# Batch 0 multiplied by base and identity while w2 loads, its rank-8 part added later, in a one-core adaptive-layer kernel

## The chip, the cores and the metric

The kernel runs on one core of one Trainium2 chip. The metric is the device time of one execution in microseconds (us). TensorE (PE) multiplies, PEld is its loading of the stationary operand, VectorE is DVE, ScalarE is ACT, GpSimd is POOL, and SyncE (SP) issues most of the transfers.

## The reference

The inputs are `x` of 8 batches with 1024 tokens and 512 features, and a condition of 8 rows with 512 features. For each batch a layer is made from the condition, applied to x, and the result goes through an 8-bit linear layer.

```
ae = layernorm(cond) * ln_g + ln_b
h = gelu(ae @ w1 + b1)
xw = h @ w2 + b2                      # w2: 512 x 8192, split into x_a and x_b: (8, 512, 8) each
layer = base_layer + einsum('bdr,bkr->bdk', x_a, x_b)
y = x + einsum('btc,bco->bto', x, layer)
x_scale = 448 / max|y| over all of y  (fp8 e4m3 quantisation of y and of weight)
out = x + bfloat16(fp8(y) @ fp8(weight).T * scales + bias)
```

All 8 layers are base_layer plus a part of rank 8. The maximum over all of y stands between the two large products.

## The kernel before

**Places.** `y` in SBUF holds x of each batch first, then y (features on partitions, in KC = 4 chunks of 128, T = 1024 tokens in two halves of N = 512). The 16 slices of w2 (1 MB each) use the same space before x comes: two slices in each batch's place, `w2_slice(n)` in `y[n // 2]`.

**The factors.** The condition goes through DVE, PE and ACT (layer norm, transpose L753, product with w1 L760, Gelu L374) into `h_spread`, L512. PE multiplies each pair of w2 slices with it ("product n", L781, 16 matmul records, n = 0 to 7; L789 adds b2 once for each side). The first four products give the factors a, the last four b. ACT copies them out of PSUM (`keep_product`, L380), `finish_factors` (L768) spreads them to `a_stack` and `b_stack`, which ACT (L425, L432) and DVE (L527) split into a high and a low part of type fp32r. `own_rows` (L533) masks the rows of one batch into `a_own`.

**The layer of a batch.** `layer` (L813) multiplies `a_own` by `b_stack` into PSUM; DVE adds `base_sb` (`sum_layer`, L548; for batch 0's first chunks L639), into whose diagonal POOL has added the identity (L350), so that x itself comes with the product; ACT makes `layer_hi` (L408; L435, L437) and DVE `layer_lo` (L555; L645). x is split in the same way by `split_x`: ACT `part_hi` (L390) and DVE `part_lo` (L538).

**The product.** `x_layer` (L835) does one half of a batch: for each of 4 output chunks and 4 input chunks three matmuls (hi*hi, hi*lo, lo*hi), 48 in all, 96 for a batch. After the first half of batch b stands `layer(b + 1)`. `keep_y` (ACT, L400) takes y out of PSUM in two granules g for each half, `max_y` (DVE, L581) takes their maximum. Batch 0 is written out, 1 to 6 run in hardware loops of two, 7 stands apart. `keep_clock` (L799) is 8 matmuls behind `layer(0)` whose result nothing reads.

**Queues.** One SP queue issues the loads in this order: condition, w1, four small vectors, b2, w2 slices 0 to 15 (each from the fifth on waits for the slice four before it), x of batch 0 first half, base, x of batch 0 second half, x of batch 1, w, x of batches 2 to 7. The ffn weight is scaled in `weight_scale` (L596 to L603) in DVE's batch 0, and rounded into `w_q` (L653 to L659) behind it.

Of the kernel before, what the change touches and what calls it, by code (L numbers as in the profile page):

```python
# [7 lines left out]
RANK = 8  # L8
P = 128
# [35 lines left out]
def adaln_ffn(nc, x, cond, base, w1, b1, w2, b2, ln_g, ln_b, w, bias, out):  # L45
# [6 lines left out]
    with ctx:  # L52
# [8 lines left out]

        y = sb("y", [P, B, KC, T], f32)
# [18 lines left out]
        cond_sb = y[0:B, LAST, 2, 0:D]  # L81


        early = ExitStack()
        with early:


            h_spread = sb("h_spread", [P, KC, PER_TILE, QUAD], f32, early)
            b2_sb = sb("b2_sb", [RANK, SIDES, D], f32, early)


            spread_b2 = sb("spread_b2", [RANK, RANK, B], f32, early)
            spread_rows = sb("spread_rows", [P, STACKS, P // QUAD, PER_STACK, RANK], f32, early)
            ae = sb("ae", [B, D], f32, early)
            bands = sb("bands", [P, P // QUAD, STACKS, PER_STACK], f32, early)

            ln_stats = sb("ln_stats", [B, nc.vector.BN_STATS_DIM], f32, early)
            ln_mv = sb("ln_mv", [B, nc.vector.BN_AGGR_DIM], f32, early)
            ln_s = sb("ln_s", [B, 3], f32, early)
            ae_t = sb("ae_t", [P, KC, B], f32, early)  # L100
            h_t = sb("h_t", [P, KC, B], f32, early)
# [28 lines left out]
        ps_t, ps_h = ps[:, 0, :], ps[:, 1, :]  # L130
        PRODUCT_BANK = 4
        FACTOR_BANK = (6, 2)
# [11 lines left out]
        x0_in = sem("x0_in")  # L144
        resid_in = [sem(f"resid_in{n}") for n in range(len(ADDED_HERE))]
# [9 lines left out]
        ae_t_ready = sem("ae_t_ready")  # L155
        h_sum = sem("h_sum")
# [8 lines left out]
        base_ready = sem("base_ready")  # L165
        own_ready = sem("own_ready")
# [41 lines left out]
        def w2_slice(n):  # L208

            return y[:, n // 2, 2 * (n % 2):2 * (n % 2) + 2, :].rearrange("p a (k n) -> p (a k) n", n=N)  # L210
# [30 lines left out]
        def _(sp):  # L241
            sp.dma_start(cond_sb, cond).then_inc(cond_in, 16)
            sp.dma_start(w1_sb, w1).then_inc(w1_in, 16)
# [4 lines left out]
            for n in range(4):  # L248
                sp.dma_start(w2_slice(n), w2_from(n)).then_inc(w2_in[n], 16)  # L249
            for n in range(4, SLICES):  # L250

                sp.wait_ge(w2_in[n % 4], 16 * (n // 4))
                if n == SLICES - 2:

                    sp.wait_ge(spread_ready, 1)
                sp.dma_start(w2_slice(n), w2_from(n)).then_inc(w2_in[n % 4], 16)

            sp.wait_ge(w2_used, 1)
            sp.dma_start(y[:, 0, :, 0:N], x[0, :, :, 0:N]).then_inc(x_in[0], 16)

            sp.dma_start(base_sb[:, :, :], base).then_inc(base_in, 16)
            sp.dma_start(y[:, 0, :, N:T], x[0, :, :, N:T]).then_inc(x0_in, 16)

            def load_x(b, par, before):

                sp.wait_ge(w2_used, b + 1)
                if before is not None:

                    sp.wait_ge(x_in[par], before)
                sp.dma_start(y[:, b, :, :], x[b]).then_inc(x_in[par], 16)  # L270

            load_x(1, 1, None)

            sp.wait_ge(w2_used, PAIRS)
            sp.dma_start(w_stage, w).then_inc(w_in, 16)
# [40 lines left out]
        def _(pool):  # L316
# [3 lines left out]
            pool.memset(bands[:, :, :, :], 1.0).then_inc(consts, 1)  # L320
# [4 lines left out]
                               pattern=[[-1, P]], channel_multiplier=1).then_inc(consts, 1)  # L325
            pool.memset(h_spread[:, :, :, :], 0.0).then_inc(spread_zero, 1)

            pool.affine_select(out=bands[:, :, :, :], in_=bands[:, :, :, :], compare_op=ALU.is_ge, fill=0.0,
# [3 lines left out]
            pool.affine_select(out=bands[:, :, :, :], in_=bands[:, :, :, :], compare_op=ALU.is_ge, fill=0.0,  # L332
# [14 lines left out]

            pool.wait_ge(base_in, 16)
            for k in range(KC):
                last = pool.tensor_tensor(base_sb[:, k, P * k:P * (k + 1)], base_sb[:, k, P * k:P * (k + 1)],  # L350
                                          ident[:, :], ALU.add)
            last.then_inc(base_ready, 1)
# [13 lines left out]
        def _(act):  # L366
# [3 lines left out]

            for m in range(KC):

                act.wait_ge(h_sum, KC)
                act.activation(h_t[:, m, :], ps_h[:, B * m:B * (m + 1)], ACT.Gelu,  # L374
                               bias=b1_col[:, m:m + 1]).then_inc(h_ready, 1)
# [6 lines left out]
            def split_x(b, h, par):  # L382
# [3 lines left out]
                if isinstance(b, int) and b == 0 and h == 1:  # L386
                    act.wait_ge(x0_in, 16)
# [15 lines left out]
            def split_layer(b, g):  # L403
                act.wait_ge(layer_summed, 2 * b + g + 1)
                if not (isinstance(b, int) and b == 0):

                    act.wait_ge(y_mm, 4 * b - 1 + g)
# [13 lines left out]

            keep_product(0)
# [4 lines left out]
            split_x(0, 0, 0)  # L427
# [5 lines left out]

            act.wait_ge(first_summed, 1)
            act.activation(layer_hi[:, :, 0:P], layer_sum[0][:, :, 0:P], ACT.Copy).then_inc(first_hi_ready, 1)  # L435
            act.wait_ge(layer_summed, 1)
            act.activation(layer_hi[:, :, P:2 * P], layer_sum[0][:, :, P:2 * P], ACT.Copy).then_inc(layer_hi_ready, 1)  # L437
            split_layer(0, 1)
            batch(0, 0)
# [3 lines left out]
            with act.Fori(0, (B - 2) // 2) as i:  # L443
                batch(2 * i + 1, 1)
                batch(2 * i + 2, 0)
# [528 lines left out]
```

## Time and profile before

| | us |
|---|---|
| median of 3 runs | 311.65 (311.59 to 313.95) |
| the profiled execution, whole | 311.75 |
| its span in the trace | 309.7 |
| PE busy | 280.4 (91%) |
| DVE busy | 181.8 (59%) |
| ACT busy | 131.5 (42%) |
| POOL busy | 33.8 (11%) |

The page's second part cuts the span into 40 slices of 7.74 us and gives the busy share of each engine in tenths, the granted clock of PE and what the transfers moved. The chain of waits follows the last instruction back through whatever released it. PE is 78% of that chain and the transfers are 15%; nearly all of the latter lie in the first 51 us.

### The profile page before, as it was taken

What the parts mean: (1) busy time and instruction counts of PE and PEld (TensorE: products, weight loads), DVE (VectorE), ACT (ScalarE), POOL (GpSimd) and SP (SyncE); (2) the same over time, 40 slices, a digit from 0 to 9 for tenths busy, and PEclk for the clock granted to TensorE, in tenths of its full rate; (3) what the DMA queues carried; (4) which work ended last, traced back from release to release, by engine and by line L of the source; (5) the groups of instructions that cost most, each with busy time, mean ns of one, the idle gap of its engine ahead of it and who ended that gap; (6) DMA issues with size and microseconds to landing.
All of it is one profiled execution on the core that took longest, in us unless ns stands there. A gap on an engine that the chain in (4) does not pass through costs nothing.

```text
span 309.7 us, 3357 instructions
## 1 busy us (share of the span) xinstructions
PE 280.4 (91%) x1297; PEld 194.9 (63%) x1303; DVE 181.8 (59%) x172; ACT 131.5 (42%) x116; POOL 33.8 (11%) x40
## 2 busy tenths in 40 slices
PE   0289966999999999999999999999999999999990
PEld 0282311688888888888888888888888544444440
DVE  2100031886796755746747738728733896999662
ACT  3000103434544515525424434433521679766661
POOL 1300000300000000000000000000000037992000
PEclk9999976999999999999999999999999999999996
DMA  6999999999949994000000000000295859999997
GB/s 202 422 424 423 422 415 398 439 423 430 430 129 469 389 288 139 0 0 0 0 0 0 0 0 0 0 0 0 93 364 222 306 144 234 276 260 261 383 421 293
DMA packets 11514, 70.46 MB, mean 227 GB/s; under 512 B 1760, under 2 KB 1760, under 8 KB 7024
## 3 DMA queue, kind: packets, MB, share of 16 engines
q1 hardware_dynamic: 9200, 61.93, 50.8%
q0 software_dynamic: 2304, 8.39, 11.7%
q8 instruction: 7, 0.11, 0.1%
q14 instruction: 3, 0.02, 0.0%
HBM read 53.53 MB, written 25.17 MB: 254 GB/s over the span
## 4 chain that ended last, share of the span: by engine, by line
PE 78%; DMA 15%; DVE 2%; SPq 1%; ACT 1%; issue 1%; DVEq 0%
PE ps L835 56%; PE ps L878 18%; DMA y<-in_w 10%; DMA y<-in_x 4%; PE ps L813 3%; DVE part_lo L538 1%; PE ps L865 1%; ACT part_hi L390 1%; PE ps L799 1%; SPq L246 1%; DVE resid_b L702 0%; ACT y L464 0%; SPq L249 0%; DVE b_stack L527 0%; DVE tile_max L570 0%
## 5 line engine op out<-in xcount | busy, mean ns | idle before, releaser
L835 PE MATMUL ps<-part_hi,layer_hi 128*128 128x512 f32 x256 | 99.8, 390 | 0.0
L835 PE MATMUL ps<-part_lo,layer_hi 128*128 128x512 f32 x256 | 99.7, 389 | 0.0
L835 PE MATMUL ps<-part_hi,layer_lo 128*128 128x512 f32 x256 | 99.6, 389 | 0.0
L581 DVE TENSOR_REDUCE tile_max<-y (+1 forms) x31 | 37.7, 1216 | 47.3 <-ACT y L400 47.3
L878 PE MATMUL ps<-y,w_q 128*128 128x512 bf16 x250 | 57.7, 387 | 0.5
L835 PEld LDWEIGHTS ps<-part_hi,layer_hi 128*128 128x128 f32 x256 | 48.1, 188 | 10.3 <-issue 0.4
L835 PEld LDWEIGHTS ps<-part_hi,layer_lo 128*128 128x128 f32 x256 | 48.1, 188 | 10.1
L835 PEld LDWEIGHTS ps<-part_lo,layer_hi 128*128 128x128 f32 x256 | 48.1, 188 | 9.6
L390 ACT ACTIVATE part_hi<-y 128x2048 fp32r (+1 forms) x16 | 30.6, 1914 | 43.7 <-PE ps L835 31.4
L878 PEld LDWEIGHTS ps<-y,w_q 128*128 128x128 bf16 x256 | 24.2, 96 | 33.7 <-DVE y L691 0.7
L538 DVE TENSOR_TENSOR part_lo<-y,part_hi 128x2048 fp32r<-128x2048 f32 x16 | 36.6, 2287 | 12.2 <-ACT part_hi L390 11.8
L400 ACT ACTIVATE y<-ps 128x1024 f32 (+1 forms) x31 | 31.4, 1014 | 20.2 <-PE ps L835 20.2
L464 ACT ACTIVATE y<-ps,bias_col,sc 128x1024 bf16<-128x1024 f32 (+1 forms) x29 | 33.4, 1181 | 11.9 <-PE ps L878 11.9
L408 ACT ACTIVATE layer_hi<-layer_sum 128x1024 fp32r<-128x1024 f32 x15 | 15.9, 1062 | 50.4 <-PE ps L835 48.5
L555 DVE TENSOR_TENSOR layer_lo<-layer_sum,layer_hi 128x1024 fp32r<-128x1024 f32 x15 | 18.3, 1222 | 14.5 <-ACT layer_hi L408 14.5
L781 PE MATMUL ps<-y,h_spread 128*32 128x512 f32 x128 | 20.6, 792 | 5.6 <-DMA y<-in_w 4.3
L362 POOL DMA_DIRECT2D out<-first_ffn x4 | 5.4, 1347 | 183.7 <-ACT first_ffn L464 183.7
L362 POOL DMA_DIRECT2D out<-y x12 | 20.9, 1873 | 1.9 <-ACT y L464 1.9
L691 DVE TENSOR_SCALAR y<-y 128x2048 int32<-128x2048 int16 (+3 forms) x16 | 19.3, 1227 | 2.8 <-ACT y L453 2.4
L548 DVE TENSOR_TENSOR layer_sum<-ps,base_sb 128x1024 f32<-128x1024 f32 x15 | 17.6, 1215 | 0.0
L781 PEld LDWEIGHTS ps<-y,h_spread 128*32 128x32 f32 x128 | 4.6, 135 | 19.7 <-issue 17.5
L683 DVE TENSOR_SCALAR y<-y,sc 128x2048 f32<-128x2048 f32 (+3 forms) x10 | 13.9, 1386 | 0.0
(83 smaller groups left out, 128.4 us busy)
## 6 DMA issues: line engine op xcount, KB each, us to landing
y<-in_w SPq DMA_DIRECT2D x18, 1024.0 KB, 9.9
y<-in_x SPq DMA_DIRECT2D x7, 2048.0 KB, 9.7
out<-y POOLq DMA_DIRECT2D x12, 512.0 KB, 7.9
resid_a<-in_x SPq DMA_DIRECT2D x4, 1024.0 KB, 6.1
resid_b<-in_x SPq DMA_DIRECT2D x4, 1024.0 KB, 7.7
out<-resid_a SPq DMA_DIRECT2D x8, 512.0 KB, 8.8
out<-resid_b SPq DMA_DIRECT2D x7, 512.0 KB, 6.1
y<-in_x SPq DMA_DIRECT2D x2, 1024.0 KB, 15.3
```

The costliest lines, as they stand in the source:

```text
L362: pool.dma_start(out[t, :, j, :], ffn(t)[:, j, :], accum_op=ALU.add).then_inc(added_by_dma, 16)
L390: act.activation(part_hi[h][:, :, :], y[:, b, :, N * h:N * (h + 1)], ACT.Copy).then_inc(x_hi, 1)
L400: act.activation(y[:, b, 2 * g:2 * g + 2, N * h:N * (h + 1)], ps[:, bank:bank + 2, :], ACT.Copy, scale=KEPT_DOWN).then_inc(y_kept, 1)
L464: act.activation(ffn(t)[:, j, cols], ps[:, 2 * j:2 * j + 2, :].rearrange("p a n -> p (a n)")[:, cols], ACT.Identity, bias=bias_col[:, j:j ...
L538: dve.tensor_tensor(part_lo[h][:, :, :], y[:, b, :, N * h:N * (h + 1)], part_hi[h][:, :, :].bitcast(f32), ALU.subtract).then_inc(x_lo, 1)
L548: dve.tensor_tensor(layer_sum[g][:, :, :], sum_banks(bank), base_sb[:, :, D // 2 * g:D // 2 * (g + 1)], ALU.add).then_inc(layer_summed, 1)
L555: dve.tensor_tensor(layer_lo[:, :, D // 2 * g:D // 2 * (g + 1)], layer_sum[g][:, :, :], layer_hi[:, :, D // 2 * g:D // 2 * (g + 1)].bitcas ...
L581: dve.tensor_reduce(tile_max[:, at:at + 1] if isinstance(b, int) else tile_max[:, bass.ds(at, 1)], src, AX.XY, ALU.max, apply_absolute_val ...
L691: dve.tensor_scalar(at.bitcast(i32), high_half(at), HALF_AND_MORE, TO_STEPS_OF_16, ALU.add, ALU.add)\
L781: last = pe.matmul(ps[QUAD * tile:QUAD * (tile + 1), PRODUCT_BANK + side, :], h_spread[:, chunk, r, :], w2_slice(2 * n + tile % 2)[:, chun ...
L835: last = pe.matmul(ps[:, first_bank + c, :], w_part, x_part[h][:, k, :], start=(k == 0 and w_part is w_hi and x_part is part_hi), stop=(k ...
L878: return pe.matmul(ps[:, 2 * j + h, :], w_q[:, k, P * j:P * (j + 1)], q(t, k, h), start=start, stop=stop)
```

## The change

The names below are those of the changed kernel. Nothing is changed behind the y part (the maximum, the ffn and the stores).

**Loads.** Base and the first half of x of batch 0 stand behind the condition, ahead of w1; the second half stands behind w2's slice 1. w2's slices lie one batch further on, so that `y[0]` is free for x. Behind w2's last slice come x of batch 1 in two halves, w (once product 6 is done) and the rest of x.

**Batch 0, first half.** ACT and DVE split base and x of batch 0 at the start. PE does the first half as 48 matmuls with base alone, in four groups of 12 between the steps of the condition. The ones on the diagonal come last, because POOL must add the identity first and ACT and DVE split those blocks again. w1's product is four matmuls that use four quarters of the array and four that add the quarters up, in place of 16.

**Batch 0, second half.** Its 48 matmuls (`second_half`) and the products alternate. Between them come `turn_across` (batch 0's factors a as stationary operand), `ranks(h)` (x times a for the half h, 12 matmuls each) and behind b's factors `add_lowrank(h)` (4 matmuls each) with batch 0's own rows of a inside. For half 1 the low-rank part adds into the open PSUM banks; for half 0, already kept in y, it is made inside batch 1's first half, and DVE adds it with `scalar_tensor_tensor`.

**Batch 1.** `layer(1)` follows the factors; the split of the first half of x of batch 1 stands on ACT behind b's factors, and on DVE between `layer_sum` and `layer_lo` of batch 1. `keep_clock` is gone. DVE takes the weight's maximum in batch 1 and scales in front of batch 2, in which it also takes batch 0's four maxima. Batch 2 is written out, and the loops hold batches 3 to 6.

```diff
@@ sync
             sp.dma_start(cond_sb, cond).then_inc(cond_in, 16)
+            sp.dma_start(base_sb[:, :, :], base).then_inc(base_in, 16)
+            sp.dma_start(y[:, 0, :, 0:N], x[0, :, :, 0:N]).then_inc(x_in[0], 16)
             sp.dma_start(w1_sb, w1).then_inc(w1_in, 16)
...
                 sp.dma_start(w2_slice(n), w2_from(n)).then_inc(w2_in[n % 4], 16)
+                if n == 1:
+                    sp.dma_start(y[:, 0, :, N:T], x[0, :, :, N:T]).then_inc(x0_in, 16)
             sp.wait_ge(w2_used, 1)
+            sp.dma_start(y[:, 1, :, 0:N], x[1, :, :, 0:N]).then_inc(x_in[1], 16)
+            sp.dma_start(y[:, 1, :, N:T], x[1, :, :, N:T]).then_inc(x1_in, 16)
@@ vector
+            def add_lowrank():
+                dve.wait_ge(lowrank_mm, 2)
+                for g in range(2):
+                    at = y[:, 0, 2 * g:2 * g + 2, 0:N]
+                    dve.scalar_tensor_tensor(at, ps[:, 2 * g:2 * g + 2, :], KEPT_DOWN, at, ALU.mult, ALU.add)\
+                        .then_inc(lowrank_added, 1)
...
             def batch(b, par, last=False):
                 if not last:
                     own_rows(b + 1)
                 split_x(b, 1)
-                if isinstance(b, int) and b == 0:
-                    weight_scale()
+                if isinstance(b, int) and b == 1:
+                    add_lowrank()
+                    weight_max()
+                if isinstance(b, int) and b == 2:
+                    dve.wait_ge(lowrank_added, 2)
+                    for h in range(2):
+                        for g in range(2):
+                            max_y(0, h, g)
@@ tensor
+            def ranks(h):
+                pe.wait_ge(across_kept, 1)
+                for k in range(KC):
+                    for j, x_part in ((0, part_hi), (0, part_lo), (1, part_hi)):
+                        last = pe.matmul(ps[:, RANKS_BANK + h, :], across[:, k, j, :], x_part[h][:, k, :],
+                                         start=(k == 0 and j == 0 and x_part is part_hi), stop=(k == KC - 1 and j == 1))
+                last.then_inc(ranks_mm, 1)
...
+            for n in range(PER_TILE):
+                product(n)
+
+            pe.wait_ge(x_lo, 2)
+            second_half(0)
+            finish_factors(0)
+            product(4)
+            second_half(1)
+            turn_across()
+            product(5)
+            second_half(2)
+            ranks(0)
+            product(6)
+            ranks(1)
+            product(7)
+            second_half(3, range(2))
+
+            pe.wait_ge(ranks_ready, HALVES)
             finish_factors(1)
-            def keep_clock(count, bank, stationary, moving):
+            second_half(3, range(2, KC))
...
-            layer(0, 4)
-            keep_clock(8, 0, b_stack[:, 0, 0:P], b_stack[:, 0, :])
-            pe.wait_ge(stack_lo, STACKS)
-            batch(0, 0)
-            with pe.Fori(0, (B - 2) // 2) as i:
-                batch(2 * i + 1, 1)
-                batch(2 * i + 2, 0)
+            layer(1, 4)
+            pe.wait_ge(ranks_ready, HALVES)
+            add_lowrank(1)
+            def add_lowrank_first():
+                pe.wait_ge(y_kept, 4)
+                add_lowrank(0)
+            batch(1, 1, between=add_lowrank_first)
+            batch(2, 0)
+            with pe.Fori(0, (B - 4) // 2) as i:
+                batch(2 * i + 3, 1)
+                batch(2 * i + 4, 0)
```

On PE, from the last w2 product to the first product with a batch's own layer, the kernel before has these rows (L781 is a w2 product, L768 the factors, L813 the layer, L799 the filler, L835 the product with x).

```order
L781 MATMUL ps<-y,h_spread 32x512 [waits w2_in3,w2_in2]
L781 MATMUL ps<-y,h_spread 32x512 x7
L768 MATMUL ps<-layer_sum,spread_rows 128x512 [waits product_kept]
L768 MATMUL ps<-layer_sum,spread_rows 128x512
L813 MATMUL ps<-b_stack,a_own 128x256 [waits own_ready,stack_lo]
L813 MATMUL ps<-b_stack,a_own 128x256 x7
L799 MATMUL ps<-b_stack 128x512 x8
L835 MATMUL ps<-part_hi,layer_hi 128x512 [waits first_lo_ready,x_lo,stack_lo]
```

In the changed kernel the same place reads as follows from the factors on (L931 the factors, L881 `second_half`, L1032 the layer, L990 `add_lowrank`, L1056 the product of batch 1).

```order
L931 MATMUL ps<-layer_sum,spread_rows 128x512 [waits product_kept,ranks_ready]
L931 MATMUL ps<-layer_sum,spread_rows 128x512
L881 MATMUL ps<-part_hi,layer_hi 128x512
L881 MATMUL ps<-part_lo,layer_hi 128x512
L881 MATMUL ps<-part_hi,layer_lo 128x512
...
L1032 MATMUL ps<-b_stack,a_own 128x256 [waits stack_lo,own_ready]
L1032 MATMUL ps<-b_stack,a_own 128x256 x3
L1032 MATMUL ps<-b_stack,a_own 128x256 [waits stack_lo]
L1032 MATMUL ps<-b_stack,a_own 128x256 x3
L990 MATMUL ps<-token_ranks,b_stack 128x512 [waits ranks_ready]
L990 MATMUL ps<-token_ranks,b_stack 128x512 x3
L1056 MATMUL ps<-part_hi,layer_hi 128x512 [waits first_lo_ready,x_lo]
```

Six matmuls of `second_half` and four of `add_lowrank` stand where only the layer and the filler stood, and the filler is gone.

On DVE at the same place the kernel before splits x first (L538), then b's factors (L527), and then makes the layer (L639 sum, L645 low part).

```order
L538 TENSOR_TENSOR part_lo<-y,part_hi 128x2048 [waits x_hi]
L527 TENSOR_TENSOR b_stack<-ps,b_stack 64x512 [waits stack_hi] x2
L639 TENSOR_TENSOR layer_sum<-ps,base_sb 128x4x128 [waits layer_mm,base_ready]
L639 TENSOR_TENSOR layer_sum<-ps,base_sb 128x4x128
L645 TENSOR_TENSOR layer_lo<-layer_sum,layer_hi 128x4x128 [waits first_hi_ready]
L645 TENSOR_TENSOR layer_lo<-layer_sum,layer_hi 128x4x128 [waits layer_hi_ready]
L548 TENSOR_TENSOR layer_sum<-ps,base_sb 128x1024 [waits layer_mm]
```

In the changed kernel DVE has there (L623 b's factors, L767 sum, L634 the split of x, L774 low part):

```order
L623 TENSOR_TENSOR b_stack<-ps,b_stack 64x512 [waits stack_hi] x2
L767 TENSOR_TENSOR layer_sum<-ps,base_sb 128x4x128 [waits layer_mm,base_ready]
L767 TENSOR_TENSOR layer_sum<-ps,base_sb 128x4x128
L634 TENSOR_TENSOR part_lo<-y,part_hi 128x2048 [waits x_hi]
L774 TENSOR_TENSOR layer_lo<-layer_sum,layer_hi 128x4x128 [waits first_hi_ready]
L774 TENSOR_TENSOR layer_lo<-layer_sum,layer_hi 128x4x128 [waits layer_hi_ready]
L643 TENSOR_TENSOR layer_sum<-ps,base_sb 128x1024 [waits layer_hi_ready,layer_mm]
```

The split of x has moved from ahead of b's factors to between the layer's sum and its low part.

## Rows read from the trace of the kernel before

**Rows 1.** The page: span, granted clock and GB/s in 40 slices

```profile
span 309.7 us, 3357 instructions
PEclk9999976999999999999999999999999999999996
GB/s 202 422 424 423 422 415 398 439 423 430 430 129 469 389 288 139 0 0 0 0 0 0 0 0 0 0 0 0 93 364 222 306 144 234 276 260 261 383 421 293
```

**Rows 2.** The chain of waits in order of time: start, us, what

```profile
27.42 9.92 DMA y<-in_w
...
37.73 13.42 DMA y<-in_x
...
51.18 1.92 ACT part_hi L390
...
53.12 2.29 DVE part_lo L538
...
59.27 11.16 PE ps L835 x48
...
71.38 21.79 PE ps L835 x96
```

**Rows 3.** Windows: stretch, its us, busy of PE PEld DVE ACT POOL, clock, DMA

```profile
36.00:42.20 6.20, 4.67 (x22) 1.11 (x22) 2.93 (x3) 1.02 (x1) 0.00 (x0) 0.99 1.02 420
42.20:43.60 1.40, 0.00 (x0) 0.03 (x1) 0.00 (x0) 0.00 (x0) 0.00 (x0) 0.50 1.00 421
43.60:48.60 5.00, 3.65 (x17) 0.69 (x18) 0.00 (x0) 0.00 (x0) 0.00 (x0) 0.50 1.01 401
48.60:52.40 3.80, 3.64 (x16) 0.65 (x16) 0.00 (x0) 1.22 (x1) 0.00 (x0) 0.51 1.03 411
...
82.30:309.70 227.40, 219.12 (x997) 158.34 (x1002) 152.55 (x132) 112.87 (x94) 26.22 (x16) 0.99 0.50 164
```

**Rows 4.** Timeline of PE, 30 to 48 us: start, us, what, [idle before <-releaser]

```profile
30.55 5.36 PE L781 MATMUL ps<-y,h_spread 128*32 128x512 f32 x48
35.83 1.98 PE L768 MATMUL ps<-layer_sum,spread_rows 128*128 128x512 f32 x4
37.75 1.92 PE L781 MATMUL ps<-y,h_spread 128*32 128x512 f32 x16
39.60 1.07 PE L789 MATMUL ps<-b_sb,spread_b 8*64 8x512 f32 x2
43.60 3.64 PE L781 MATMUL ps<-y,h_spread 128*32 128x512 f32 x16 [2.93 <-DMA y<-in_w]
```

**Rows 5.** Timeline of all engines, from b's factors to the first product

```profile
53.62 1.98 PE L768 MATMUL ps<-layer_sum,spread_rows 128*128 128x512 f32 x4 [1.39 <-ACT layer_sum L380]
...
56.19 1.22 PE L813 MATMUL ps<-b_stack,a_own 128*128 128x256 f32 x8 [0.58 <-DVE b_stack L527]
57.04 1.29 DVE L639 TENSOR_TENSOR layer_sum<-ps,base_sb 128x512 f32<-128x512 f32 x2
...
57.77 0.63 ACT L435 ACTIVATE layer_hi<-layer_sum 128x512 fp32r<-128x512 f32 x1 [1.52 <-DVE layer_sum L639]
...
58.43 1.30 DVE L645 TENSOR_TENSOR layer_lo<-layer_sum,layer_hi 128x512 fp32r<-128x512 f32 x2
```

**Rows 6.** Timeline of the start: POOL's identity, the transposes, the first w2 products

```profile
10.93 0.28 POOL L324 TENSOR_SCALAR_AFFINE_SELECT ident<-ident 128x128 f32<-128x128 f32 x1 [9.48 <-issue]
...
12.35 1.87 PE L753 MATMUL ps<-ident,ae 8*128 8x8 f32 x8 [12.35 <-POOL bands L332]
...
23.63 5.99 PE L781 MATMUL ps<-y,h_spread 128*32 128x512 f32 x32 [1.31 <-DVE h_spread L512]
```

**Rows 7.** The page's costliest groups: busy, mean ns of one, idle before

```profile
L835 PE MATMUL ps<-part_hi,layer_hi 128*128 128x512 f32 x256 | 99.8, 390 | 0.0
...
L581 DVE TENSOR_REDUCE tile_max<-y (+1 forms) x31 | 37.7, 1216 | 47.3 <-ACT y L400 47.3
...
L548 DVE TENSOR_TENSOR layer_sum<-ps,base_sb 128x1024 f32<-128x1024 f32 x15 | 17.6, 1215 | 0.0
```

More of the change, by code:

```diff
@@ L420, in batch @@
                     keep_y(b, 1, g, 4 * par, waited=True)
+            split_x(0, 1, 0)
+            for g in range(2):
+                keep_y(0, 0, g, 0)
             keep_product(0)
@@ L748, in _, with base_mm @@
         def _(pe):
-            pe.wait_ge(consts, 6)
+            def base_mm(c, k, w_part, x_part, h, start=False, stop=False):
+                return pe.matmul(ps[:, c, :], w_part[:, k, P * c:P * (c + 1)], x_part[h][:, k, :], start=start, stop=stop)
+            OFF_DIAGONAL = [(c, k) for c in range(KC) for k in range(KC) if k != c]
+            pe.wait_ge(layer_hi_ready, 2)
+            pe.wait_ge(x_hi, 1)
+            for c, k in OFF_DIAGONAL:
+                base_mm(c, k, layer_hi, part_hi, 0, start=(k == (c == 0)))
+            pe.wait_ge(consts, 4)
             pe.wait_ge(ae_ready, 1)
@@ L790, in _, with second_half @@
                               b2_sb[:, side, :], start=False, stop=False)
-                if n == PER_TILE:
-                    finish_factors(0)
+            def second_half(c, ks=range(KC)):
+                if c % 2 == 0 and ks[0] == 0:
+                    pe.wait_ge(y_kept, c // 2 + 1)
+                for k in ks:
+                    base_mm(c, k, layer_hi, part_hi, 1, start=(k == 0))
+                    base_mm(c, k, layer_hi, part_lo, 1)
+                    last = base_mm(c, k, layer_lo, part_hi, 1)
+                if c % 2 and ks[-1] == KC - 1:
+                    last.then_inc(y_mm, 1)
@@ new lines, in turn_across @@
+            def turn_across():
+                pe.wait_ge(own_ready, 1)
+                pe.wait_ge(ident_r_ready, 1)
+                for k in range(KC):
+                    last = pe.matmul(ps[:, ACROSS_BANK + k // 2, D // 2 * (k % 2):D // 2 * (k % 2 + 1)],
+                                     a_own[:, P * k:P * (k + 1)],
+                                     ident_r[:, :].rearrange("p (j n) -> p j n", j=2).unsqueeze(2)
+                                     .broadcast_to([P, 2, P // QUAD, QUAD]), start=True, stop=True)
+                last.then_inc(across_mm, 1)
@@ L793, in _ @@
             finish_factors(1)
-            def keep_clock(count, bank, stationary, moving):
-                for _ in range(count):
-                    pe.matmul(ps[:, bank, :], stationary, moving, start=True, stop=True)
+            second_half(3, range(2, KC))
             def layer(b, first_bank):
@@ L840, in x_layer, with batch @@
                     last.then_inc(y_mm, 1)
-            def batch(b, par, last=False):
-                x_layer(b, 0, 4 * par)
+            def batch(b, par, last=False, between=None):
+                x_layer(b, 0, 4 * par, between=between)
                 if not last:
```

273 lines of the change are left out of this document (192 added, 81 removed).

## The prediction

> **What bounds the kernel now.** I read the page's slices first, then the chain of waits, then windows and timelines around the places where the chain changes engine. The slices show transfers at 400 to 440 GB/s from about 8 us to 85 us and the span of 309.7 us [rows 1]. The chain has two parts. Up to 51.15 us it is transfers: every link of w2 is four slices in 9.92 us, so a slice of 1 MB takes 2.48 us; slice 7 lands at 27.4 us and slice 11 at 37.3 us, and the first half of x of batch 0 at 51.15 us. Then come ACT and DVE with the split of x, the last factors and layer 0, and from 59.27 us PE multiplies without a gap [rows 2]. 96 matmuls take 21.79 us there, 0.227 us each. From 82.3 us to the end PE is busy 219.1 of 227.4 us at a clock of 0.99 [rows 3]. So the first 59 us are set by the loads, the rest by the count of matmuls, and between 24 and 53 us PE has idle time.
>
> Batch 1's first half begins half way through the 96 matmuls that start at 71.38, at 71.38 + 10.90 = 82.28 us. What follows it is 309.70 - 82.28 = 227.42 us, and the change leaves that nearly as it is. The question is when the changed kernel begins batch 1.
>
> **The start of the changed kernel.** Base, both halves of x of batch 0 (3 MB) come ahead of w2's slice 7. It lands at 27.4 + 3 x 2.48 = 34.8 us. The first slice of the page moves only 202 GB/s [rows 1]; a queue that is filled from the start can win back up to 1 us of this, so 33.8 to 34.8. PE's start: the first five loads of 1 MB were down by 27.4 - 9.9 = 17.5 us [rows 2], so the stream began at 5.1 us or, with the slack of the first slice, near 4; base and x then land by about 9 us, ACT splits x in 1.92 us [rows 2], and PE starts near 10.8 us. The w2 products before ran at 3.0 us each up to 28.5 us (two in 5.99 us, [rows 6]) and 1.79 us later (three in 5.36 us, [rows 4]), though the page gives full clock to both; that is the half of the clock, 1.2 against 2.4 GHz, and I take it for the first 5 to 7 us of the new work too. 48 base matmuls at 0.227 us are 10.9 us, some 12 of them at double price (+2.7), the transposes 1.0 to 1.87 us [rows 6], w1's quarters and their sum about 2 us (8 matmuls of the price of L768's, 0.43 us a pass, 1.98 for four [rows 4], the quarters side by side). 10.8 + 10.9 + 2.7 + 1.5 + 2 = 27.9 us for the first w2 product. POOL's identity is there at 11.2 us [rows 6] and its four adds end near 14.5, ahead of the diagonal group, so they are hidden. Three products and b2 (3 x 1.75 + 1.0) bring PE to 34.2 us: the load and PE arrive together. I start product 3 at 34.6 us, and it ends at 36.4.
>
> **The interleaved stretch.** From there PE has more work than the loads leave time for: a pair of slices comes every 4.96 us, and a product with a quarter of `second_half` is 1.71 + 2.73 = 4.4 us, with `ranks`, b2 and factors between them. Matmul time up to the last factors: `second_half` 3.5 quarters x 2.73 = 9.5; `ranks` 2 x 2.73 = 5.5; products 4 to 7 at 1.71 = 6.8; factors a 1.72; b2 0.86; `turn_across` 0.5. Sum 24.9 us. A change between products (stationary of 32 columns) and full matmuls costs something: L781's 48 end 12 x 0.43 = 5.16 us after their start, at 35.7, and L768 starts at 35.83; L768's four passes end at 37.55, and the next starts at 37.75 [rows 4]. That is 0.14 to 0.2 us each; eleven such changes are 1.8 us. The Trainium skill (TensorEngine Tiling, Restrictions and Gotchas) says that changing the tiling mode drains the engine. A whole drain would be a matmul's 0.390 us less its spacing of 0.227, 0.16 us [rows 7], and eleven would be 1.8 us too; the rule speaks against a change that alternates, but row and rule leave it at this size. The last factors start at 36.4 + 24.9 + 1.7 = 63.0 us. Slice 15 lands near 55 to 56 us, so PE and not the load sets this; x of batch 1 (about 59 us) is hidden too. If every change were free the start would be 61.2; if each cost a whole 0.39 us, 65.5.
>
> **From the last factors to batch 1.** Before, L768 started at 53.62, the layer at 56.19, DVE's sum 0.85 us later, the product at 59.27 [rows 2, 5]. Now the six matmuls of `second_half` stand ahead of the layer: 1.72 + 0.2 + 1.37 = 3.3 us after the factors' start, and the sum begins at +4.2. It takes 1.29 us, to +5.5. Here DVE does the split of x, 2.29 us [rows 2], ahead of the low part: +7.8, then half of L645's 1.30, +8.4, and the first product of batch 1 at +8.6 (before it was 5.65). ACT's `layer_hi` (0.63, [rows 5]) is ready long before. So batch 1 starts at 63.0 + 8.6 = 71.6 us, 10.7 us earlier than before. PE has its layer (0.95) and `add_lowrank` (0.91) until +5.2, and is idle from 68.2 to 71.6, 3.4 us, with no filler.
>
> **The clock.** Before, PE was idle from 40.67 to 43.60 us, and the granted clock fell to 0.5 at about 42.1, 1.5 us into that gap; it stayed there through 5.0 us with 3.65 us of work and rose only at 52.4, 3.8 us after the run that began at 48.6 [rows 3]. A product took 3.64 us at that level against 1.79 [rows 4]. The new gap is longer, and it meets dense work behind it. I count a fall, and with work without pause 3.8 us at half clock: 1.9 us lost. The bounds are 0 (no fall) and 5.1 (half of the whole low stretch of 10.3 us). The Trainium skill (TensorE: Matmul & The Clock Gate, the part on HAM oscillation) says that an array left waiting between bursts is throttled and the next burst starts cold. By that rule the fall is certain; this trace shows it once for a shorter gap.
>
> **Batch 1 and 2.** `add_lowrank(0)` inside batch 1 is 4 x 0.227 = 0.91 us on PE. It waits for `y_kept` 4: ACT's `layer_hi` of the second granule (after DVE's 1.22 sum) and two `keep_y` end at +13.5, PE arrives at +14.1, so it is just hidden. DVE's two `scalar_tensor_tensor` stand nowhere in this trace; the nearest rows are the sum of PSUM and SBUF over the same 1024 elements at 1.215 us and, as upper end, the split at 2.29 us [rows 2, 7]. At 1.22 each they end 0.7 us before `layer(2)` wants the second bank; at 2.29 each PE would wait 1.4 us. I take 1.22 and nothing, by the row with the same shape and sources. In batch 2 DVE has four more maxima, 4 x 1.22 = 4.9 us [rows 7]. Its chain there is: weight scaling on DVE and ACT's 2.0 us of scaling ahead of the split of x (end 1.4 us before PE wants it), 4.9 us, two own maxima 2.4, two sums 2.4, split 2.3, low part 1.2. That is 13.2 us after the split's end, and PE does 1.4 + 10.9 us in that time: `layer_lo` of batch 3 comes 0.9 us late. Bounds 0 and 2. With PE later for any reason only in batch 1, this stall stays, as all of it hangs on PE's events.
>
> Removed and costless: `keep_clock` (2.0 us) lay inside a wait. `w_q`, x of batch 7 and the four copies of x to out come some 30 us later; PE needs the last x near 185 us and the copies at 244 us, and between 124 and 217 us the queues move nothing [rows 1].
>
> **Sum.** 71.6 + 227.4 + 0.9 (`add_lowrank`) + 0.9 (DVE in batch 2) + 1.9 (clock) = 302.7 us of span. The profiled execution was 311.75 with a span of 309.7, 2.05 more, and 0.1 above the median of 311.65. 302.7 + 2.05 = 304.75, less 0.1: **304.6 us**, 7.0 us or 2.3% less. The forecast's own range is 302.5 to 307.
>
> **The rivals.** *The clock holds* (0.22). PE comes to this gap from 30 us of full matmuls, where before it came from products and the 8-row b2 matmuls with 4.67 us of work in 6.2 [rows 3]; that may hold the clock over the gap. Then 304.6 - 1.9 = 302.7; with free changes of tiling (-1.8) 300.9.
>
> *The early part is late* (0.20). All of the base matmuls might run at 1.2 GHz, as PE did up to 28.5 us before [rows 6]: the remaining 36 cost 36 x 0.2 = 7.2 us more, with the slack to the load about nothing. Product 3 would start 5 to 7 us later: 309.6 to 311. Half of that is likelier, since here dense work comes earlier: 307 to 308.5. Against it: those few small matmuls before 23.6 us were no load for the array.
>
> *It does nothing* (0.05): the loads are in truth the bound, as 21 MB must land instead of 18 before batch 1 can start, and small stalls on SP or in DVE's longer chain eat the rest. For it the last slice would have to land 8 us later than 56 us; at a steady 420 GB/s I see no reason.
>
> *Slower* (0.03): half clock through the whole interleaved stretch. At 1.2 GHz its 24.9 us become 49.8, batch 1 starts near 96 us and the time is 329. It decides from the point where 14 us of matmul work in the first 72 us run at half clock beyond what I counted (+7 us). For it speaks that the low clock held from 42.1 to 52.4 with PE busy 73% of a stretch. Against it, at half clock a pair's work (8.8 us) is longer than the 4.96 us between pairs, so PE would never wait, and the clock rose in such a run [rows 3].
>
> **Chances.** Forecast 0.50, clock holds 0.22, early part late 0.20, nothing 0.05, slower 0.03. About 1% is what a measurement of this kernel can tell from no change. Faster by over 1% (below 308.5): 0.50 + 0.22 + most of 0.20 = 0.87. Within 1%: 0.10. Slower: 0.03. The range reaches from the clock case with cheap changes to the late start: 301 to 309.
>
> **What would show it.** Batch 1's first product near 71.6 us; the last factors near 63; product 3 near 34.6; no idle PE of over 1 us between 36 and 63 us; a gap of about 3.4 us before batch 1 with the clock at 0.5 behind it; a PE wait near 1 us for `layer_lo` of batch 3; 227.4 us plus these from batch 1 to the end. It is wrong if PE waits for w2 after 36 us, if `y_kept` 4 or `lowrank_added` holds PE in batch 1, or if the clock is low for over 8 us behind 30 us.

## The result, and the profile after

The changed kernel takes 304.38 us (median of 4 runs, 303.34 to 305.67) against 311.76 us before (median of 4, 311.59 to 313.95). The ratio is 0.9747 with an interval of 0.9709 to 0.9785, so 2.5% less. Run again later beside the experiments, it took 303.70 us (6 runs) against 312.41 us: 0.9716 (0.9684 to 0.9748). The forecast was 304.6 us, with a range of 301 to 309.

The profiled execution took 305.67 us, the longest of the first four, with a span of 303.6 us. The rows below are from it and must be read against that time. These are lines of the page that answer to [rows 1]: the span, the granted clock and the GB/s in 40 slices of 7.59 us, and the chain by engine.

```profile
span 303.6 us, 3321 instructions
...
PEclk9999999997899999999999999999999999999997
...
GB/s 249 392 410 420 425 417 420 379 291 436 423 311 1 0 2 1 0 415 374 311 285 2 0 0 0 0 0 0 162 368 161 354 134 247 272 236 280 385 416 309
...
PE 83%; DMA 9%; SPq 2%; DVE 1%; issue 1%; ACT 0%; DVEq 0%
```

The transfers' share of the chain fell from 15% to 9% and PE's rose from 78% to 83%. The low clock has moved from slices 6 and 7 of the kernel before to slices 10 and 11. The chain of waits in order of time (start, us, what) answers to [rows 2]. L944 is a w2 product, L881 the product with base, L983 `ranks`, L931 the factors, L1032 the layer, L990 `add_lowrank`, L1056 the product of a batch with its own layer.

```profile
25.32 9.93 DMA y<-in_w
35.26 0.14 issue
35.39 1.92 PE ps L944 x16
37.32 2.97 PE ps L881 x12
...
53.08 2.79 PE ps L983 x12
...
64.16 1.72 PE ps L931 x4
...
67.85 1.29 DVE layer_sum L767 x2
69.14 0.73 DVE part_lo L634
...
71.25 0.70 DVE layer_lo L774
...
72.08 8.63 PE ps L1056 x24
80.71 0.94 PE ps L990 x4
81.64 5.46 PE ps L1056 x24
```

Slice 7 lands at 35.25 us, and from there PE is on the chain without a break to the last factors. Then DVE holds it until batch 1 starts at 72.08 us; before, batch 1 started at 82.28 us. Its first 24 matmuls take 8.63 us, the next 24 take 5.46. The windows (stretch, its us, busy of PE, PEld, DVE, ACT and POOL, granted clock, transfers) answer to [rows 3]:

```profile
36.00:63.00 27.00, 27.00 (x151) 14.77 (x141) 6.18 (x8) 4.20 (x6) 0.00 (x0) 1.00 0.99 395
...
68.00:72.10 4.10, 1.17 (x7) 0.67 (x6) 4.10 (x5) 1.55 (x3) 0.00 (x0) 0.92 1.00 428
72.10:78.00 5.90, 5.90 (x14) 4.64 (x15) 3.20 (x4) 4.29 (x4) 0.00 (x0) 0.50 0.99 425
87.10:303.60 216.50, 208.47 (x950) 149.26 (x954) 151.32 (x136) 108.16 (x90) 26.24 (x16) 0.99 0.52 169
```

PE is busy for all of 36 to 63 us at full clock, has 1.17 of 4.10 us of work ahead of batch 1, and runs at half clock from 72.1 to 78 us. Between 12 and 235 us the list of PE's waits has only these, with total us, times and longest:

```profile
PE ps L1056 <- DVE layer_lo L774: 2.9, 1, 2.9
PE ps L944 <- DMA y<-in_w: 0.6, 1, 0.6
```

### The profile page after: what moved, and what is told of

It reads as the page before. It is cut to its first block, busy times and chain, and to the rows that moved or that the text cites. A ratio compares the mean times of both kernels' runs of the same rounds, so it can differ in the third digit from the quotient of the medians.

```text
span 303.6 us, 3321 instructions
## 1 busy us (share of the span) xinstructions
PE 280.8 (92%) x1301; PEld 194.7 (64%) x1307; DVE 185.1 (61%) x182; ACT 135.4 (45%) x124; POOL 34.3 (11%) x41
## 4 chain that ended last, share of the span: by engine, by line
PE 83%; DMA 9%; SPq 2%; DVE 1%; issue 1%; ACT 0%; DVEq 0%
PE ps L1056 51%; PE ps L1104 18%; DMA y<-in_w 9%; PE ps L881 4%; PE ps L944 3%; PE ps L1032 2%; PE ps L983 2%; PE ps L931 1%; SPq L290 1%; PE ps L1091 1%; SPq L277 1%; DVE layer_sum L767 0%; ACT y L539 0%; DVEq L52 0%; PE ps L952 0%
## 5 line engine op out<-in xcount | busy, mean ns | idle before, releaser
L1056 PE MATMUL ps<-part_hi,layer_hi 128*128 128x512 f32 x224 | 88.6, 396 | 2.9 <-DVE layer_lo L774 2.9
L1056 PE MATMUL ps<-part_lo,layer_hi 128*128 128x512 f32 x224 | 88.5, 395 | 0.0
L1056 PE MATMUL ps<-part_hi,layer_lo 128*128 128x512 f32 x224 | 88.2, 394 | 0.0
L676 DVE TENSOR_REDUCE tile_max<-y (+1 forms) x31 | 37.2, 1215 | 34.6 <-ACT y L452 34.6
L1056 PEld LDWEIGHTS ps<-part_hi,layer_hi 128*128 128x128 f32 x224 | 42.8, 191 | 12.5 <-DVE part_lo L634 3.3
L1056 PEld LDWEIGHTS ps<-part_hi,layer_lo 128*128 128x128 f32 x224 | 42.8, 191 | 9.0
L1056 PEld LDWEIGHTS ps<-part_lo,layer_hi 128*128 128x128 f32 x224 | 42.8, 191 | 8.8
L634 DVE TENSOR_TENSOR part_lo<-y,part_hi 128x2048 fp32r<-128x2048 f32 x15 | 34.3, 2288 | 7.2 <-ACT part_hi L442 6.9
L881 PE MATMUL ps<-part_hi,layer_hi 128*128 128x512 f32 x32 | 14.2, 514 | 11.3 <-ACT part_hi L412 11.3
L650 DVE TENSOR_TENSOR layer_lo<-layer_sum,layer_hi 128x1024 fp32r<-128x1024 f32 x13 | 15.9, 1222 | 11.3 <-ACT layer_hi L459 11.3
L881 PEld LDWEIGHTS ps<-part_hi,layer_hi 128*128 128x128 f32 x32 | 7.6, 240 | 16.3 <-issue 14.8
L944 PE MATMUL ps<-y,h_spread 128*32 128x512 f32 x128 | 15.2, 597 | 0.6 <-DMA y<-in_w 0.6
L643 DVE TENSOR_TENSOR layer_sum<-ps,base_sb 128x1024 f32<-128x1024 f32 x13 | 15.3, 1215 | 0.0
## 6 DMA issues: line engine op xcount, KB each, us to landing
y<-in_x SPq DMA_DIRECT2D x6, 2048.0 KB, 10.2
```

Of the source, the lines that this page charges most:

```text
L634: dve.tensor_tensor(part_lo[h][:, :, :], y[:, b, :, N * h:N * (h + 1)], part_hi[h][:, :, :].bitcast(f32), ALU.subtract).then_inc(x_lo, 1)
L650: dve.tensor_tensor(layer_lo[:, :, D // 2 * g:D // 2 * (g + 1)], layer_sum[g][:, :, :], layer_hi[:, :, D // 2 * g:D // 2 * (g + 1)].bitcas ...
L676: dve.tensor_reduce(tile_max[:, at:at + 1] if isinstance(b, int) else tile_max[:, bass.ds(at, 1)], src, AX.XY, ALU.max, apply_absolute_val ...
L881: return pe.matmul(ps[:, c, :], w_part[:, k, P * c:P * (c + 1)], x_part[h][:, k, :], start=start, stop=stop)
L944: last = pe.matmul(ps[QUAD * tile:QUAD * (tile + 1), PRODUCT_BANK + side, :], h_spread[:, chunk, r, :], w2_slice(2 * n + tile % 2)[:, chun ...
L1056: last = pe.matmul(ps[:, first_bank + c, :], w_part, x_part[h][:, k, :], start=(k == 0 and w_part is w_hi and x_part is part_hi), stop=(k ...
```

## The experiments

The nine kernels were measured in three groups: experiments 1 to 4, then 5 and 6 with the changed kernel once more, then 7 and 8. Each group has its own runs of the kernel before (medians 311.71, 312.41 and 312.71 us), so between groups the ratios are the better measure.

### 1. A filler in the wait ahead of batch 1

```diff
             add_lowrank(1)
 
+            pe.wait_ge(layer_summed, 1)
+            for _ in range(12):
+                pe.matmul(ps[:, 4, :], b_stack[:, 0, 0:P], b_stack[:, 0, :], start=True, stop=True)
```

> The changed kernel with 12 matmuls of no use (0.227 us each, 2.7 us) behind add_lowrank(1), started when the layer's first sum is out of PSUM, so that the wait ahead of batch 1 stays 3 us long for the product but PE is not idle in it. Theory (the gap makes the granted clock fall, and the fall costs 3.2 us: 24 matmuls in 8.63 us instead of 5.45): batch 1 starts at 72.1 us as before, no stretch at 0.5 behind it, time 301.0 to 301.8, about 3 us less than the changed kernel's 304.4. Rival (the fall comes from something else, such as the whole stretch of alternating shapes, or the gap costs nothing beyond the wait): the first 24 matmuls again take 8 to 9 us and the time stays at 304 to 305.

Measured: 303.40 us (302.59 to 303.93), ratio 0.9716 (0.9683 to 0.9748). The chain of waits of this kernel:

```profile
69.20 3.02 PE ps L1077 x12
72.22 5.59 PE ps L1056 x24
```

Batch 1 starts at the same place, and the first 24 matmuls take 5.59 us. The mean granted clock of the six executions is 0.991 to 0.996; in the ten of the changed kernel it is 0.983 to 0.993. That speaks for the idle time as what lets the clock fall. But the time is neither the 301.0 to 301.8 us of the theory nor the 304 to 305 of the rival, since the expected 3 us came from the profiled execution alone. By the ratios (0.9747 and 0.9716 for the changed kernel) the filler is worth 0 to 1.0 us, and the intervals overlap. The reason is seen in the second profile of the changed kernel. Its chain and its windows have at the same place

```profile
72.34 7.13 PE ps L1056 x24
```

```profile
72.30:75.40 3.10, 3.06 (x7) 2.48 (x8) 1.98 (x3) 1.43 (x2) 0.00 (x0) 0.50 1.04 444
```

The clock is back at full behind 75.4 us there, where the first profile has it at half until past 78 us. In experiment 3 the same wait of 2.9 us made no fall at all in the profiled execution, and the 24 matmuls took 5.71 us. Against that the fall cost 2.9 us in the first profile and 1.4 in the second (3.2 and 1.7 against the bare 24 spacings of 0.227, 5.45 us). So a gap of one length was followed by three outcomes in three profiles. What decides between them is not shown.

### 2. The split of batch 1's first half moved out of the gap

On ACT the split goes ahead of the second copy of the products, on DVE ahead of b's factors.

```diff
@@ scalar
             ranks_high(1)
+            split_x(1, 0, 1)
             keep_product(1)
...
-            split_x(1, 0, 1)
@@ vector
             ranks_low(1)
+            split_x(1, 0)
...
-            split_x(1, 0)
```

> The changed kernel with the split of the first half of x of batch 1 moved: on ACT from behind b's factors to ahead of keep_product(1), on DVE from between the layer's sum and its low part to behind ranks_low. x of that half landed at 58.5 us, ACT can split at 61.4 and DVE at 63.3 to 65.6, just ahead of b's factors (65.7). Theory (the wait of 2.9 us ahead of batch 1 is that split on DVE, and the clock falls for its length): batch 1 starts 2.2 us earlier, the gap is 0.7 us, the clock does not fall, 2.2 + 3.2 = 5.4 us less, 299.0 us. Rival one (the split only moves the delay: b's factors or keep_product(1) come late by as much): batch 1 starts near 72 and the time is 301 to 304. Rival two (x lands too late for it): PE waits for part_lo, DVE's b_stack starts after 66.5.

Measured: 300.44 us (300.26 to 301.84), ratio 0.9633 (0.9600 to 0.9666). The chain of waits, and the one wait of PE there:

```profile
67.73 0.70 DVE layer_sum L767
68.46 0.64 ACT layer_hi L504
...
69.12 0.70 DVE layer_lo L773
...
69.96 5.72 PE ps L1055 x24
```

```profile
PE ps L1055 <- DVE layer_lo L773: 0.9, 1, 0.9
```

Batch 1 starts 2.1 us earlier, the wait shrinks from 2.9 to 0.9 us, and no fall follows. The gain over the changed kernel is 2.6 to 3.6 us by the ratios (0.9716 and 0.9747 against 0.9633): 2.1 from the split, and the rest fits the fall that does not come. The time is 1.4 us above the 299.0 expected, since that again took the profiled execution's 3.2 us as the price of the fall. The place of this one split is worth 30 to 45% of what the whole change brought. It was moved on ACT and on DVE together, so no run tells the two apart.

### 3. Less work for PE in the interleaved stretch

```diff
             def ranks(h):
...
-                for k in range(KC):
+                for k in range(1):
```

> The changed kernel with ranks(0) and ranks(1) cut from 12 matmuls to 3 each, that is 18 matmuls less (4.1 us) in the interleaved stretch; the low-rank part of batch 0 is computed from the first 128 features only. Theory (between 36 us and the last factors PE and not the load of w2 is the bound, slice 15 having landed at 55.7 us): the last factors start 4.1 us earlier, at 59.9, and the time is 300.0 to 300.6. Rival (the loads are the bound, or become it at once): PE waits for w2 slices ahead of product 6 or 7 and less than 2 us of the 4.1 show, 302.4 to 304.4.

Measured: 299.21 us (297.33 to 301.21, 4 runs), ratio 0.9588 (0.9533 to 0.9643). From product 3 to the last factors the chain has

```profile
36.70 1.92 PE ps L944 x16
...
54.37 0.70 PE ps L983 x3
...
61.26 1.72 PE ps L931 x4
...
69.18 5.71 PE ps L1056 x24
```

24.56 us from product 3 to the last factors, where the changed kernel had 64.16 - 35.39 = 28.77: 4.2 us less for 18 matmuls of 0.227 (4.1 us). No wait for w2 stands behind product 3. In this stretch PE and not the load was the bound. The time is 0.8 us below the lower end expected, 300.0, in a kernel with four runs that spread over 3.9 us; the expectation had kept the fall of the clock in, and the profile has none. The start of product 3 is 1.3 us later here, and its wait names the load, beside the same wait of 2.9 us ahead of batch 1 as in the changed kernel:

```profile
PE ps L1056 <- DVE layer_lo L774: 2.9, 1, 2.9
PE ps L944 <- DMA y<-in_w: 1.5, 1, 1.5
```

The load therefore moves the start of the stretch by up to 1.3 us from one profile to another; inside the stretch PE did not wait for it.

### 4. The kernel before without its filler

```diff
             layer(0, 4)
-            keep_clock(8, 0, b_stack[:, 0, 0:P], b_stack[:, 0, :])
```

> The kernel before without keep_clock (8 matmuls, 2.0 us, in a wait of the layer). PE is then idle for 2.1 us, shorter than the 2.9 us gaps in which the clock fell in both kernels. If any gap of about 2 us makes the clock fall, batch 0's first matmuls take 0.455 us each for some us and the time is 313.3 to 315; if only a gap near 3 us does, the time stays at 311.7, within 0.3 us. The change took the filler away and made the gap longer, so this tells which of the two mattered.

Measured: 313.04 us (311.18 to 316.20, 10 runs) against 311.71 us (311.08 to 313.71, 17 runs), ratio 1.0018 (0.9985 to 1.0052) without the run of 316.20. The interval shows no difference, and neither reading of the expectation (313.3 to 315, or 311.7 within 0.3) is met by the median. The profiled execution, one of the long ones at a span of 313.7 us, has these rows in its timeline and its windows:

```profile
60.81 0.76 PE L835 MATMUL ps<-part_hi,layer_hi 128*128 128x512 f32 x1 [2.35 <-DVE layer_lo L645]
```

```profile
53.30:56.70 3.40, 2.95 (x4) 1.18 (x4) 2.45 (x2) 1.00 (x2) 2.83 (x4) 0.50 1.09 440
56.70:60.10 3.40, 1.70 (x9) 1.01 (x8) 2.60 (x5) 1.39 (x3) 0.40 (x1) 1.00 0.97 412
60.10:67.00 6.90, 6.19 (x15) 4.87 (x16) 5.59 (x6) 3.30 (x3) 0.00 (x0) 0.51 1.04 438
```

```profile
60.81 14.05 PE ps L835 x48
```

After 2.35 us of idle time the clock is at half, and 48 matmuls take 14.05 us in place of 11.16 [rows 2]. So a gap of 2.35 us can be followed by a fall too. Whether it was enough by itself is not shown: the clock had been at half at 53.3 to 56.7 us already, under the last factors and behind a wait of 3.1 us, before the place of the filler. That earlier fall also made 1.5 us of this execution's excess (the factors took 3.45 us in place of 1.98 [rows 5]), so the long executions cannot be put down to the missing filler alone (five of the ten took 313 us or more, of the 17 with the filler four). Whether the filler served the kernel before, and how often a gap of 2.35 us is followed by a fall, stays open.

### 5. The wait for slices 6 and 7 filled

```diff
-            for n in range(PER_TILE):
+            for n in range(PER_TILE - 1):
                 product(n)
 
             pe.wait_ge(x_lo, 2)
             second_half(0)
+            product(PER_TILE - 1)
             finish_factors(0)
```

This is put on top of experiment 2.

> The kernel of e2_split with the first quarter of batch 0's second half moved from behind product 3 to ahead of it. PE waits 0.6 us for w2's slices 6 and 7 there, while x's second half has been split since 30.4 us. Theory (that wait is the only one for a load, and the only slack of the early part): product 3 starts when the quarter is done, near 37.6, and everything behind it comes 0.5 to 0.6 us earlier: 299.8 to 300.0 against 300.4. Rival (the early matmul work has slack to the loads that is worth more): over 1 us. Rival two: no change, since the added matmuls meet another wait.

Measured: 300.88 us (299.97 to 301.37), ratio 0.9629 (0.9600 to 0.9658), the same as experiment 2; the expected 0.5 to 0.6 us did not come, and rival two held. Beside it the changed kernel ran as a control.

> The changed kernel itself, on the chip and in the call of the next three, as their measure: 303.3 to 305.7 us as in its first runs, median near 304.4. Where it varies, the mean granted clock of an execution varies with it (0.992 at 303.3 us, 0.983 at 305.7), since the fall ahead of batch 1 comes in some executions and not in others, or lasts 3 or 7 us.

It measured 303.70 us (302.62 to 304.94). The granted clock of its executions goes from 0.985 at 304.94 us to 0.993 at 302.62, as before. The wait for w2 is gone in experiment 5, but a new one stands in its place:

```profile
PE ps L930 <- ACT layer_sum L432: 0.7, 1, 0.7
```

The factors a wait for ACT's copy of the products, which the quarter of `second_half` had covered.

### 6. A warm start that held POOL up

The kernel of experiment 5 with 55 small matmuls from 1 us on.

```diff
+            pe.wait_ge(consts, 3)
+            for n in range(55):
+                last = pe.matmul(ps[:, 7, 0:P], ident[:, :], ident[:, :], start=True, stop=True)
+            last.then_inc(warmed, 1)
@@ gpsimd
             pool.wait_ge(consts, 3)
+            pool.wait_ge(warmed, 1)
             pool.affine_select(out=ident
```

> The kernel of e5_reorder with 55 small matmuls of no use (fp32, 128 columns) on PE from 1 us on, while it waits for base and x, so that the 12 first base matmuls do not run at half clock (0.455 us each, 5.46 us instead of 2.73). Theory (PE's work is the bound from its first matmul on once the quarter fills the wait for slices 6 and 7): the first w2 product starts 2.7 us earlier; of this the loads of slices 4 to 7 take some, and the gain over e5_reorder is 1 to 2.7 us, 297.5 to 299 us. Rival (the early part is hidden behind the loads, so half clock at the start costs nothing): same time as e5_reorder, PE idle ahead of product 3 by 2 to 3 us.

Measured: 312.91 us (311.36 to 314.12), ratio 1.0019 (0.9996 to 1.0041), 12 us more than experiment 5. The semaphore was the fault. The chain:

```profile
16.93 9.89 issue
26.82 0.29 POOL ident L361
...
27.16 1.88 PE ps L900 x8
```

POOL's wait ended at 16.9 us, and its `affine_select` still began only 9.9 us later. The kernels before and after show a like delay from the start of the program (9.48 us of "issue" in [rows 6], 9.78 in the profile after), where it is hidden. Moved behind a wait, it came on the chain. The small matmuls themselves did what they were put in for: the first 12 base matmuls behind them took 3.00 us in place of 5.46.

```profile
16.36 3.00 PE L882 MATMUL ps<-part_hi,layer_hi 128*128 128x512 f32 x12
```

Then PE waited 7.8 us for the identity, the granted clock behind that wait was 0.50, and the next 12 took 5.42 us. What the warm start is worth in time cannot be read from this run, and experiment 8 repeats it without the semaphore.

### 7. Both waits filled

```diff
             second_half(0)
             product(PER_TILE - 1)
+            second_half(1, range(1))
             finish_factors(0)
             product(4)
-            second_half(1)
+            second_half(1, range(1, KC))
```

> The kernel of e5_reorder with three of the twelve matmuls of batch 0's second quarter moved from behind product 4 to ahead of the factors a. In e5_reorder the wait for slices 6 and 7 was gone (0.7 us) but the factors waited 0.7 us for ACT's copy of the products, which the first quarter had hidden before. Theory (there is one slack of 0.7 us, and it only went to another wait): both waits are gone, the last factors start at 63.2 to 63.4 instead of 63.8 to 64.0, the time is 0.6 us below e2_split and e5_reorder, 299.8 to 300.1. Rival (the two kernels differ by other things than PE's waits): 300.4 to 300.9 as before.

Measured: 300.13 us (299.95 to 300.96), ratio 0.9611 (0.9584 to 0.9637). Neither wait is left, and the last factors start at 63.67 us (expected 63.2 to 63.4) against 63.82 in experiment 5 and 64.04 in experiment 2. The step is 0.15 to 0.4 us in the traces, and the intervals of the ratios overlap. It is there in the rows but not clear of the measurement.

### 8. A warm start that holds nobody up

```diff
+            pe.wait_ge(half_step_there, 1)
+            for _ in range(32):
+                pe.matmul(ps[:, 7, 0:P], half_step[:, 0:1].to_broadcast([P, P]), half_step[:, 0:1].to_broadcast([P, P]),
+                          start=True, stop=True)
```

> The kernel of e7_order with 32 small matmuls (fp32, 128 columns, on a constant tile that POOL sets at 1 us and nobody changes) on PE from 1.1 to about 11 us. In e6_warm 55 such matmuls ran until 16.6 us and, through the semaphore on which POOL waited for them, made POOL's identity 15 us late; here nothing waits for them but PE. Theory (the first 12 base matmuls at half clock, 5.0 to 5.5 us instead of 2.73, are on the path of PE, and 1 us of the 2.5 is taken by the loads of slices 6 and 7 at 35.3): product 3 starts at 35.3 to 35.6 instead of 37.1, the time is 1.5 to 1.8 us below e7_order, 298.2 to 298.5. Rival (the start is hidden by the loads): PE waits 2 us or more ahead of product 3, the time that of e7_order.

Measured: 299.69 us (299.32 to 300.63), ratio 0.9594 (0.9568 to 0.9621). The timeline of PE, its waits, and the chain:

```profile
1.12 9.59 PE L887 MATMUL ps<-half_step 128*128 128x128 f32 x64 [1.12 <-POOL half_step L353]
11.15 3.01 PE L880 MATMUL ps<-part_hi,layer_hi 128*128 128x512 f32 x12 [0.45 <-ACT part_hi L412]
```

```profile
PE ps L948 <- DMA y<-in_w: 1.9, 3, 1.2
```

```profile
36.34 9.92 DMA y<-in_w
46.26 0.14 issue
46.40 1.92 PE ps L948 x16
```

The 12 base matmuls take 3.01 us instead of 5.46, as wanted. But the gain over experiment 7 is 0.4 us by the medians, with overlapping intervals, and not 1.5 to 1.8: PE now waits for w2 three times (1.9 us in all), and the chain runs over the load up to slice 11 at 46.26 us. Neither theory held as written. The expectation had allowed for the wait at slices 6 and 7 and not for the same wait at 10 and 11, since product 5 starts at 46.8 us without the warm start, only 0.5 us behind the landing of its load here. The half clock at the start is hidden almost completely by the loads.

By its median this is the shortest of the kernels that compute the whole result, 4.1% below the kernel before, though not clear of experiment 7. The load of w2 up to 46 us, and the matmul work from there on, are now both on its chain.

## Why the prediction was right, point by point

**Where batch 1 starts.** Predicted 71.6 us, measured 72.08. All that the change gains is gained there, 10.2 us in the profiles, and behind it some is given back. Experiment 3 shows that this gain is limited by PE's work, as the prediction had it.

**Product 3.** Predicted 34.6, measured 35.39, with PE waiting 0.6 us for the load. Load and PE did meet there. The second execution waited 2.4 us and started at 35.63, so the load set it both times. The slice landed 0.4 us behind the late end of 33.8 to 34.8. The first slice of the page did move more, 249 GB/s in place of 202, but the next two moved 392 and 410 in place of 422 and 424 [rows 1], so the allowance for a queue filled from the start did not come.

**The interleaved stretch.** Predicted 26.6 us from product 3's end to the last factors, measured 64.16 - 37.32 = 26.84 by the chain. The toll for changing between the two array shapes was taken as 0.14 to 0.2 us. In the chain a product with what follows it takes 1.85 us and a quarter 2.95, against 1.71 and 2.73 for the matmuls alone. The two changes of a pair therefore cost 0.36 us, 0.18 each. The Trainium skill (TensorEngine Tiling, Key Properties) has the rule that a change of tiling mode drains the engine. The trace agrees, at this small price: the prediction had put a whole drain at 0.16 us. That a drain is what the 0.18 us are is not shown.

**From the last factors to batch 1.** Predicted 8.6 us, measured 7.9 (64.16 to 72.08). The order of the steps was right, with the split on DVE between sum and low part. The sum began 3.7 us behind the factors and not 4.2: the 0.2 put for a change ahead of the layer did not come, and the sum followed the layer's start by 0.6 us and not 0.85. Another 0.2 came from the split, whose successor started at 71.25, 2.1 us behind it at a duration of 2.28. The wait of 3.4 us was 2.9.

**The clock.** This is the term that was sized wrongly for the profiled execution: 1.9 us predicted, 3.2 us measured (8.63 - 5.45). For the median it was rather too high: the ratios of experiments 1 and 2 leave 0 to 1.0 and 0.5 to 1.5 us for it. The prediction gave a fall as certain in its sum and kept "the clock holds" as a rival with 302.7 us. The profiles show both behind the same wait: 1.7 us lost in one of the changed kernel, 3.2 in the other, 0.3 with the clock full throughout in experiment 3. The rule of the Trainium skill (TensorE: Matmul & The Clock Gate, the part on HAM oscillation) says that a burst behind an idle wait starts cold. The first two of these traces agree with it and the third does not; the waits of the page's own example are mostly longer than the 2.9 us here. A forecast should have carried the spread into the range of single executions, not a single price.

**Batch 1 and 2.** `y_kept` 4 and `lowrank_added` held nobody up, as forecast: the low-rank matmuls follow at 80.71 us without a wait. `scalar_tensor_tensor` took 2.35 us for two, as the sum of PSUM and SBUF does, which was the row chosen for it. The wait for `layer_lo` of batch 3 was predicted at 0.9 us and is 0.2: the 96 matmuls of batch 2's second half and batch 3's first take 21.99 us where the others take 21.79. The step that failed is the price of DVE's chain. Its rows in the timeline are

```profile
109.05 6.85 DVE L676 TENSOR_REDUCE tile_max<-y 128x1 f32<-128x1024 f32 x6
115.81 2.34 DVE L643 TENSOR_TENSOR layer_sum<-ps,base_sb 128x1024 f32<-128x1024 f32 x2
```

Six maxima in a row take 6.85 us, 1.14 each and not the duration of 1.22. From the split's end at 109.13 us to the end of the low part at 121.49 the ten operations take 12.4 us in place of 13.2, and the split ended 1.7 us before PE wanted it and not 1.4.

**The rest.** Behind batch 2 the kernel is as it was. The sum of the measured terms is 72.08 + 227.4 + 0.9 + 0.2 + 3.2 = 303.8, against a span of 303.6. The later load of x of batch 7 and the later copies cost nothing.

**The rivals.** "The early part is late" did not happen. By the spacing of its matmuls (12 in 5.46 us) PE was at half speed until about 16.6 us, though the granted clock in the profile's rows reads 1.00 there. The first w2 product started at 28.3 us against 27.9 predicted, and experiment 8 shows that the half clock in it was almost all hidden. "It does nothing" fell with experiment 3, but experiment 8 shows how near it was: once 2.5 us of PE's early work is gone the loads bind at product 5. "Slower" had no row for it, as the clock was full from 36 to 63 us. The price of the late start was also summed too low: 36 matmuls at 0.455 in place of 0.227 us are 8.2 us more and not 7.2.

**By luck.** The median agrees to 0.2 us, better than the terms do: batch 1 started 0.5 us later than the sum had it, the wait in batch 2 was 0.7 us shorter, and the price of the clock varies by some 3 us from one execution to another. The second set of runs has its median 0.9 us below the forecast.

## What to carry to other kernels

Work that needs no part of a long load can be moved under it until the engine is busy through all of the load, and its worth is then read from the engine's own sum. Below that, hiding more gains little: in experiment 8, 2.5 us less at the start were worth 0.4 in the time. When a wait is left in front of the dense part, look at what stands in it on the other engines before looking for a filler: moving one split by a few instructions gave 2.6 to 3.6 us here, the filler at most 1.0. And take the spacing of an engine's operations from a run of them in the timeline, not from the duration of one.

## What the runs showed of the hardware

- The same idle time ahead of dense matmuls was followed by different clocks. Behind waits of 2.9 us, 24 matmuls took 8.63, 7.13 and 5.71 us in three executions. One wait of 2.35 us was followed by half clock in the only profile with it, where the clock had been low shortly before, and waits of 0.9 us in the profiles of experiments 2, 5, 7 and 8 by none.
- POOL's first `affine_select` began 9.5 (before) and 9.8 us (after) behind the instruction ahead of it at the start of the program, and 9.9 us behind a wait that ended at 16.9 us (experiment 6). What it does in that time no row shows.
- Small matmuls on a constant tile brought PE to full speed ahead of the real work: 12 matmuls in 3.00 (experiment 6) and 3.01 us (experiment 8) instead of 5.46. The granted clock in the rows reads 1.00 for the first 12 of experiments 7 and 8 alike, so at the start of an execution the speed has to be read from the spacing.
